# Attention rows written among the value transfers, six band loads from ScalarE's queue

## The chip, the cores and the metric

The kernel runs on one core of a Trainium2 chip. The metric is the device time of one execution in microseconds (us), lower is better. Three runs of the kernel before gave 3469.11, 3485.4 and 3498.94 us; the median is 3485.4 us.

## The reference

The input is an image batch x of 4 x 128 x 128 pixels with 128 channels, float32. Two layers follow each other, each with a residual and a group norm (32 groups) ahead of it:

```python
# layer 0: convolutional self-attention over 3x3 windows
att = softmax(einsum('bhwc,oc->bhwo', x, w_qkv) as (B, N, heads=4, 9, 9) * hd**-0.5)
v   = einsum('pij,bnpj->bnpi', w_v, patches3x3(x))        # 9 values of 128 channels per pixel
out = einsum('bhnpq,bhnqd->bhnpd', att, v)                # 9 results per pixel and head
y   = fold3x3(out)                                        # add each result to its own neighbour pixel
x   = x + einsum('bhwc,oc->bhwo', y, w_proj)
# layer 1: batch norm, signs, then a 3x3 convolution with scaled sign weights, residual
```

Layer 0 is the stage of the change. Its attention weights (324 per pixel, 36 x 9) and its nine value vectors per pixel are both computed on the chip, and each output row is the product of a band of attention weights with the values of the pixels around it.

## The kernel before, in words

After a short stage on the weights and the group statistics, layer 0 goes over the 512 image rows two at a time. Such a step is called *step s* here; there are 256 row pairs and a few steps more for filling and draining. All engines run the same sequence of steps in loops written out by hand, four steps (u = 0 to 3) to a loop body, and meet by semaphores alone. In step s:

- TensorE (PE) computes the logits (`ps_l`, L651) and the values (`ps_v`, L641) of row pair s, the projection of pair s-6 (L690), a transposition for pair s+2 (L625), and the band products of pair s-4 (`ps_y <- band, vt`, L675), in two parts. The first part comes between the second and the third group of values and waits until the bands and the value tiles of its pair are there.
- ScalarE (ACT) rounds the values to float16 (`v_s`, L734, three per step), takes the exponential of the logits (L744) between the second and the third of them, then x, the attention rows' high half (L762) and a carry (L766).
- VectorE (DVE) takes the maximum and the difference of the logits (L780, L782), the low half of the values (L807), the sum and reciprocal of the softmax (L788, L791), the residual row (L829) and the fold of the band product (`y_s`, L839). GpSimd (POOL) normalises the attention weights (`an`, L887), makes the low half of the attention rows (`a_s`, L862) and prepares the next rows of x (`xn`).

The values and the attention weights have to change their layout between being computed and being multiplied: 117 partitions hold nine values each of thirteen pixels. This is done by transfers, all issued from SyncE's queue (SP), once for every two steps, that is for four image rows; half 0 and half 1 of each buffer take turns:

- In an even step, `load_values` issues ten transfers `vt <- v_s` (L580; 234 KB each, two of them 216 KB), SBUF to SBUF. Then SP waits for the attention rows (`alo_done`) and writes them to a scratch in HBM (`a_scratch <- a_s`, L604; 648 KB).
- In the odd step after it, `load_bands` waits until that write has landed (`s_wa`, L587) and issues thirteen transfers `band <- a_scratch` (L590; 50.6 KB each, nine partitions each), which put the weights in place as a band.
- The band product of those four rows begins in the next even step, so the bands have one step to arrive and the value tiles two.

In every step SP also loads two rows of x (L570) and stores two finished rows (`x_scratch`, L610). At the beginning of a step it waits until the band product of the step before is done (`y_done`). What is issued from one queue is issued in program order: SP goes to the next transfer only when the one before has been issued.

Layer 1 (L961 and after) runs when all of layer 0 is done and takes the last 450 us or so; the change does not touch it.

Of the kernel before, what the change touches and what calls it, by code (L numbers as in the profile page):

```python
# [31 lines left out]
W = 128  # L32
# [3 lines left out]
K2 = 9  # L36
# [116 lines left out]
def build_kernel(nc, x, w_qkv, w_v, w_proj, gamma, beta, w_bin, out):  # L153
# [14 lines left out]
    def after(eng, sem, count):  # L168

        if isinstance(count, int) and count <= 0:  # L170
            return
        eng.wait_ge(sem, count)  # L172

    def place(i, u, d):

        return (u + d) % 4, i + (u + d) // 4

    with ExitStack() as ctx:
# [22 lines left out]
        with ExitStack() as l0:  # L201
# [23 lines left out]
            with ExitStack() as c:  # L225
# [37 lines left out]
                with nc.Block() as block:  # L263
                    @block.sync
                    def _(sp):
                        sp.dma_start(wq_in[0:108], w_qkv.rearrange("(a p) c -> p a c", p=108)).then_inc(s_ld[0], 16)
                        sp.dma_start(wv_in[:], w_v.rearrange("q i j -> i q j")).then_inc(s_ld[1], 16)
                        sp.dma_start(wp_in[:], w_proj).then_inc(s_ld[2], 16)
                        sp.dma_start(wb_in[:], w_bin.rearrange("a b i o -> i (a b) o")).then_inc(s_ld[3], 16)
                        sp.dma_start(gam[:], gamma.rearrange("(c a) -> c a", a=1)).then_inc(s_gb, 16)  # L270
                        sp.dma_start(bet[:], beta.rearrange("(c a) -> c a", a=1)).then_inc(s_gb, 16)
                        for k in range(4):
                            load_chunk(sp, 0, k)

                        sp.wait_ge(s_zero, 1)
                        for k in (0, WP - 1):
                            sp.dma_start(a_d[:, k, :], zero[:]).then_inc(s_pad, 16)
                        sp.wait_ge(s_pad, 32)
                        sp.wait_ge(s_gb, 32)
# [198 lines left out]
            with ExitStack() as c:  # L478
# [59 lines left out]
                def valid(i, u, d):  # L538
                    return not isinstance(i, int) or 0 <= 4 * i + u + d < NP
# [21 lines left out]
                with nc.Block() as block:  # L561
                    @block.sync
                    def _(sp):
                        def load_x(i, u, d):
                            slot, it = place(i, u, d)
                            p = 4 * i + u + d
                            if isinstance(i, int):
                                after(sp, keep_done, p - 3)
                                after(sp, t_done, p - 3)
                            sp.dma_start(x_in[:, slot], xr_v[bass.ds(2 * p, 2)].rearrange("r w c -> w r c")).then_inc(s_xl[slot], 16)  # L570

                        def load_values(i, u):
                            s = 4 * i + u
                            slot, it = place(i, u, -1)
                            half = slot // 2
                            sp.wait_ge(vlo_done, 3 * s)
                            for t in range(TILES):
                                j0, j1 = int(t == 0), JT - int(t == TILES - 1)
                                p0 = TILES * j0 + t - 1
                                sp.dma_start(vt[K2 * j0:K2 * j1, half, t].rearrange("k r c -> k (r c)"),  # L580
                                             v_s[p0:p0 + TILES * (j1 - j0 - 1) + 1:TILES, half].rearrange("j q r c -> j q (r c)")
                                             ).then_inc(s_rv[half], 16)

                        def load_bands(i, u):
                            slot, it = place(i, u, -2)
                            half = slot // 2
                            sp.wait_ge(s_wa[half], 16 * (it + 1))  # L587
                            av = a_d[half].rearrange("(j t) (q c) -> j q t c", j=JT, q=K2)
                            for j in range(JT):
                                sp.dma_start(band[K2 * j:K2 * (j + 1), half, :, j:j + 3, :].rearrange("q t m c -> q t (m c)"),  # L590
                                             av[j]).then_inc(s_ra[half], 16)

                        def step(i, u):
                            s = 4 * i + u


                            after(sp, y_done, least(i, s - 4))
                            if valid(i, u, 4):
                                load_x(i, u, 4)
                            if u % 2 == 0 and valid(i, u, -1):  # L600
                                load_values(i, u)
                                sp.wait_ge(alo_done, s)
                                half = place(i, u, -1)[0] // 2
                                sp.dma_start(a_d[half][1:W + 1], a_s[:, half].rearrange("p k r l d -> p (k r l d)")).then_inc(s_wa[half], 16)  # L604
                            if u % 2 == 1 and valid(i, u, -2):
                                load_bands(i, u)
                            if valid(i, u, -6):
                                slot, it = place(i, u, -6)
                                sp.wait_ge(x1_done, s - 5)
                                sp.dma_start(x1_d[bass.ds(2 * s - 12, 2)].rearrange("r w c -> w r c"), x1_s[:, slot]).then_inc(s_st[slot], 16)  # L610

                        run_steps(sp, step)
                        for k in range(4):
                            sp.wait_ge(s_st[k], 16 * IT)
# [109 lines left out]

                    @block.scalar
                    def _(act):
                        def values_hi(i, u, g):
                            s = 4 * i + u
                            act.wait_ge(v_done, 3 * s + g + 1)
                            if g == 0 and u % 2 == 0:  # L730
                                after(act, s_rv[u // 2], 16 * TILES * i)
                            vp = v_s[:, u // 2, 3 * g:3 * g + 3, 2 * (u % 2):2 * (u % 2) + 2].rearrange(
                                "p q r (h l d) -> p q (r h) l d", l=2, d=HD)
                            act.activation(vp[:, :, :, 0, :], ps_v[(u + g) % 2][:, 0:768].rearrange("p (q h d) -> p q h d", q=3, d=HD),  # L734
                                           ACT.Copy).then_inc(vhi_done, 1)

                        def step(i, u):
                            s = 4 * i + u
                            if valid(i, u, 0):
                                values_hi(i, u, 0)  # L740
                                values_hi(i, u, 1)
                                act.wait_ge(d_done, 2 * s + 2)
                                ep = e[:, u % 2].rearrange("p r x q -> p (r x q)")
                                act.activation(ep, ep, ACT.Exp, scale=exp_scale[:, 0:1]).then_inc(e_done, 1)  # L744
# [371 lines left out]
```

## Time and profile before

| | |
|---|---|
| median of three runs | 3485.4 us |
| profiled execution, its own time | 3486.44 us |
| span in the profile | 3484.7 us |
| busy: PE, DVE, POOL, ACT | 2853.2, 2372.5, 1914.4, 1459.3 us |
| mean granted TensorE clock | 0.925 |
| transfers of the hardware queue, share of 16 engines | 67.9% |
| PE idle ahead of the band product (L675) | 436.8 us |

All times are from one profiled execution on the one core. Busy times are of instructions; a DMA instruction appears on SP for as long as it takes to issue it, and not while its data moves. The data's movement is seen in the DMA share (the mean busy share of the core's 16 DMA engines) and in GB/s. PEclk is the granted TensorE clock, 1.00 being full speed.

### The profile page before, as it was taken

The page shows a single profiled execution, that of the slowest core. Times are in us where ns is not written, and L with a number is a line of the kernel's source. Part 1 is how long each engine was busy: PE and PEld are TensorE (multiplying, and loading weights), DVE is VectorE, ACT ScalarE, POOL GpSimd, SP SyncE. Part 2 cuts the span into 40 slices and gives each one's busy share as a digit, 9 for nine tenths or more (in the row PEclk, how much of TensorE's full clock was granted, in tenths as well). Part 3 has the DMA queues.
Part 4 walks back from the last instruction along what each step waited for, and adds up shares of the span by engine and source line. Part 5 has one row for each costly group of instructions (what it writes and reads, how often), then busy time and mean ns, then how long its engine had stood idle before and what let it go on. Part 6 is the DMA issues. An engine that isn't in the chain of part 4 may idle for free. (4 is left out here: it accounts for less than half of the span.)

```text
span 3484.7 us, 158867 instructions
## 1 busy us (share of the span) xinstructions
PE 2853.2 (82%) x64859; PEld 2591.0 (74%) x64859; DVE 2372.5 (68%) x3770; ACT 1459.3 (42%) x2220; POOL 1914.4 (55%) x2452
## 2 busy tenths in 40 slices
PE   7778788878888888878887878888888888768887
PEld 3367778877777877777877878777778777657777
DVE  9866666666666666656665656666666666569998
ACT  4454444444444444444444444444444444311121
POOL 1055655555565655556655556665555665525555
PEclk9899998999999998999998999999899999879999
DMA  6467667776777777767767777777777777636665
GB/s 240 171 166 194 180 189 196 194 192 182 187 189 194 194 193 194 194 184 191 194 187 187 192 192 196 196 188 187 191 188 195 196 194 192 187 96 176 177 176 161
DMA packets 629673, 650.85 MB, mean 187 GB/s; under 512 B 46560, under 2 KB 461220, under 8 KB 625064
## 3 DMA queue, kind: packets, MB, share of 16 engines
q1 hardware_dynamic: 629160, 642.58, 67.9%
q8 instruction: 497, 8.14, 1.0%
q14 instruction: 16, 0.13, 0.0%
HBM read 188.34 MB, written 152.06 MB: 98 GB/s over the span
## 5 line engine op out<-in xcount | busy, mean ns | idle before, releaser
L675 PE MATMUL ps_y<-band,vt 117*64 117x45 f16 (+1 forms) x40960 | 914.7, 209 | 436.8 <-issue 253.5
L675 PEld LDWEIGHTS ps_y<-band,vt 117*64 117x64 f16 x40960 | 851.8, 122 | 511.7 <-issue 288.7
L734 ACT ACTIVATE v_s<-ps_v 128x768 f16<-128x768 f32 x768 | 621.4, 809 | 1231.0 <-PE ps_v L641 1228.8
L807 DVE TENSOR_TENSOR v_s<-ps_v,v_s 128x768 f16<-128x768 f32 x768 | 721.4, 954 | 509.5 <-ACT v_s L734 507.1
L641 PE MATMUL ps_v<-wv_h,xn 128*128 128x128 f16 x9216 | 973.6, 229 | 18.3 <-issue 10.2
L641 PE MATMUL ps_v<-wv_l,xn 128*128 128x128 f16 x4608 | 876.5, 229 | 3.6 <-issue 3.5
L887 POOL TENSOR_TENSOR an<-e,ri 128x648 f32<-128x648 f32 x256 | 481.1, 1879 | 715.3 <-issue 556.5
L641 PEld LDWEIGHTS ps_v<-wv_h,xn 128*128 128x128 f16 x9216 | 780.8, 103 | 51.0 <-issue 9.4
L862 POOL TENSOR_TENSOR a_s<-an,a_s 128x648 f16<-128x648 f32 x256 | 376.0, 1469 | 393.3 <-ACT a_s L762 391.1
L641 PEld LDWEIGHTS ps_v<-wv_l,xn 128*128 128x128 f16 x4608 | 473.6, 103 | 28.4 <-issue 7.3
L780 DVE TENSOR_REDUCE mx<-ps_l 128x36 f32<-128x324 f32 x512 | 252.0, 492 | 337.8 <-PE ps_l L651 337.4
L651 PE MATMUL ps_l<-wq_h,xn 128*128 128x324 f16 x1024 | 301.2, 307 | 28.2 <-issue 18.1
L1091 POOL TENSOR_TENSOR o_s<-conv,x 128x512 f32<-128x512 f32 x128 | 202.5, 1582 | 207.4 <-DVE conv L1079 207.4
L839 DVE TENSOR_TENSOR y_s<-ps_y,carry 128x512 f32<-128x512 f32 x256 | 177.1, 692 | 177.9 <-PE ps_y L675 174.6
L690 PE MATMUL ps_m<-wp,y_s 128*128 128x128 f32 x2048 | 289.2, 285 | 5.0 <-DVE y_s L839 4.3
L1008 PE MATMUL ps_c<-wbin,xb 128*128 128x128 f16 x4512 | 274.1, 220 | 0.0
L762 ACT ACTIVATE a_s<-an 128x648 f16<-128x648 f32 x256 | 190.1, 742 | 183.2 <-POOL an L887 183.1
L782 DVE TENSOR_TENSOR e<-ps_l,mx 128x324 f32<-128x324 f32 x512 | 253.7, 495 | 17.6
L1008 PEld LDWEIGHTS ps_c<-wbin,xb 128*128 128x128 f16 x4512 | 258.6, 98 | 0.0
L690 PEld LDWEIGHTS ps_m<-wp,y_s 128*128 128x128 f32 x2048 | 253.1, 194 | 6.1 <-DVE y_s L839 4.8
L766 ACT ACTIVATE carry<-ps_y 128x512 f32<-128x512 f32 x256 | 150.9, 589 | 166.6 <-DVE y_s L839 166.2
L744 ACT ACTIVATE e<-e,exp_scale 128x648 f32<-128x648 f32 x256 | 211.7, 827 | 0.0
(179 smaller groups left out, 3383.2 us busy)
## 6 DMA issues: line engine op xcount, KB each, us to landing
vt<-v_s SPq DMA_DIRECT2D x1024, 234.0 KB
band<-a_scratch SPq DMA_DIRECT2D x1664, 50.6 KB
a_scratch<-a_s SPq DMA_DIRECT2D x128, 648.0 KB, 5.5
vt<-v_s SPq DMA_DIRECT2D x256, 216.0 KB
xc<-in_x SPq DMA_DIRECT2D x32, 1024.0 KB, 4.8
x_in<-in_x SPq DMA_DIRECT2D x256, 128.0 KB, 4.1
x_scratch<-x_s SPq DMA_DIRECT2D x256, 128.0 KB, 4.5
x<-x_scratch SPq DMA_DIRECT2D x128, 256.0 KB, 2.9
```

Of the source, the lines that this page charges most:

```text
L641: last = pe.matmul(ps_v[k][:, o:o + C], xn[:, a, row, TILES * dj:TILES * dj + W], wv[b][:, q * C:(q + 1) * C], start=n == 0, stop=n == 2)
L651: last = pe.matmul(ps_l[:, 0:LOG], xn[:, a, row, TILES:TILES + W], wq[b][:], start=n == 0, stop=n == 2)
L675: last = pe.matmul(o[:, col:col + hi - lo, r:r + 3], vt[0:KT, slot // 2, t, row, 64 * h:64 * h + 64], win[:, h, l, lo:hi, :], start=tile = ...
L690: last = pe.matmul(ps_m[:, r * C:(r + 1) * C], y_s[:, slot, a, off:off + W], wp[:, a, :], start=a == 0, stop=a == 1)
L734: act.activation(vp[:, :, :, 0, :], ps_v[(u + g) % 2][:, 0:768].rearrange("p (q h d) -> p q h d", q=3, d=HD), ACT.Copy).then_inc(vhi_done, 1)
L744: act.activation(ep, ep, ACT.Exp, scale=exp_scale[:, 0:1]).then_inc(e_done, 1)
L780: dve.tensor_reduce(mx[:, r, :], lv, AX.X, ALU.max).then_inc(mx_done, 1)
L782: dve.tensor_tensor(e[:, u % 2, r], lv, mx[:, r, :].unsqueeze(2).to_broadcast([P, NPH, K2]), ALU.subtract).then_inc(d_done, 1)
L807: dve.tensor_tensor(vp[:, :, :, 1, :], ps_v[(u + g) % 2][:, 0:768].rearrange("p (q h d) -> p q h d", q=3, d=HD), vp[:, :, :, 0, :], ALU.su ...
L862: pool.tensor_tensor(a_rows((u - 1) % 4, 1), an[:].rearrange("p r q (j c) -> p r (q j) c", c=DH), a_rows((u - 1) % 4, 0), ALU.subtract).th ...
L887: pool.tensor_tensor(an[:], e[:, u % 2].rearrange("p r x q -> p r q x"), ri[:, u % 2].unsqueeze(2).to_broadcast([P, 2, K2, NPH]), ALU.mult ...
L1008: last = pe.matmul(o, src[:, dj:dj + W], wbin[:, 3 * di + dj, :], start=di == 0 and dj == 0, stop=di == 2 and dj == 2)
```

## The change

The edit has two parts. First, the write of the attention rows to the scratch is issued after the fourth of the ten value transfers, with the same wait ahead of it, where it came behind all ten. Second, `load_bands` on SP issues seven of the thirteen band loads (those with even j), and a new `load_bands` on ACT issues the other six, in the odd step between the second `values_hi` and the exponential, behind waits for `y_done` and for the landed write. The semaphores and the number of increments that PE waits for are the same; so are the number and the sizes of all transfers.

```diff
@@ load_values (SP)
                             for t in range(TILES):
+                                if t == 4:
+                                    sp.wait_ge(alo_done, s)
+                                    sp.dma_start(a_d[half][1:W + 1], a_s[:, half].rearrange("p k r l d -> p (k r l d)")).then_inc(s_wa[half], 16)
                                 j0, j1 = int(t == 0), JT - int(t == TILES - 1)
@@ load_bands (SP)
-                            for j in range(JT):
+                            for j in range(0, JT, 2):
                                 sp.dma_start(band[K2 * j:K2 * (j + 1), half, :, j:j + 3, :].rearrange("q t m c -> q t (m c)"),
                                              av[j]).then_inc(s_ra[half], 16)
@@ step (SP)
                                 load_values(i, u)
-                                sp.wait_ge(alo_done, s)
-                                half = place(i, u, -1)[0] // 2
-                                sp.dma_start(a_d[half][1:W + 1], a_s[:, half].rearrange("p k r l d -> p (k r l d)")).then_inc(s_wa[half], 16)
@@ block.scalar (ACT)
+                        def load_bands(i, u):
+                            slot, it = place(i, u, -2)
+                            half = slot // 2
+                            act.wait_ge(s_wa[half], 16 * (it + 1))
+                            av = a_d[half].rearrange("(j t) (q c) -> j q t c", j=JT, q=K2)
+                            for j in range(1, JT, 2):
+                                act.dma_start(band[K2 * j:K2 * (j + 1), half, :, j:j + 3, :].rearrange("q t m c -> q t (m c)"),
+                                             av[j]).then_inc(s_ra[half], 16)
+
@@ step (ACT)
                                 values_hi(i, u, 0)
                                 values_hi(i, u, 1)
+                            if u % 2 == 1 and valid(i, u, -2):
+                                after(act, y_done, least(i, s - 4))
+                                load_bands(i, u)
+                            if valid(i, u, 0):
                                 act.wait_ge(d_done, 2 * s + 2)
```

How the queues stand, first on SP, in the body of the loop of layer 0 before the change: the second even step of the body and the beginning of the odd step behind it (`a_written0` is the semaphore `s_wa[0]`).

```order
L580 DMA vt<-v_s 108x1x1024 [waits vlo_done]
L580 DMA vt<-v_s 117x1x1024 x8
L580 DMA vt<-v_s 108x1x1024
L604 DMA a_scratch<-a_s 128x2592 [waits alo_done]
L610 ISA [waits x1_done]
L610 DMA x_scratch<-x_s 128x2x128
L172 REGISTER_ALU
L570 ISA [waits y_done]
L570 DMA x_in<-in_x 128x2x128
L587 ISA
L590 DMA band<-a_scratch 9x10x288 [waits a_written0]
L590 DMA band<-a_scratch 9x10x288 x12
```

The same place on SP in the changed kernel:

```order
L583 DMA vt<-v_s 117x1x1024 x3
L580 DMA a_scratch<-a_s 128x2592 [waits alo_done]
L583 DMA vt<-v_s 117x1x1024 x5
L583 DMA vt<-v_s 108x1x1024
L610 ISA [waits x1_done]
L610 DMA x_scratch<-x_s 128x2x128
L172 REGISTER_ALU
L570 ISA [waits y_done]
L570 DMA x_in<-in_x 128x2x128
L590 ISA
L593 DMA band<-a_scratch 9x10x288 [waits a_written0]
L593 DMA band<-a_scratch 9x10x288 x6
```

The write has moved ahead of six value transfers, so that these six, a store and a load of x now lie between it and the band loads that wait for it; of the thirteen band loads seven are left.

On ACT, in that odd step before the change (`v_s` is the rounding of the values, `e` the exponential):

```order
L734 ACTIVATE v_s<-ps_v 128x3x8x32 [waits v_done]
L742 ISA
L744 ACTIVATE e<-e,exp_scale 128x648 [waits d_done]
L729 REGISTER_ALU [waits x1_done,x_loaded1]
L734 ACTIVATE v_s<-ps_v 128x3x8x32 [waits v_done]
```

And in the changed kernel:

```order
L743 ACTIVATE v_s<-ps_v 128x3x8x32 [waits v_done]
L733 DMA band<-a_scratch 9x10x288 [waits a_written0,y_done]
L733 DMA band<-a_scratch 9x10x288 x5
L755 ISA
L757 ACTIVATE e<-e,exp_scale 128x648 [waits d_done]
L738 REGISTER_ALU [waits x1_done,x_loaded1]
L743 ACTIVATE v_s<-ps_v 128x3x8x32 [waits v_done]
```

Six transfers and two waits now stand on ACT ahead of the exponential in every odd step. Even steps of ACT are as they were.

## Rows read from the trace of the kernel before

**Rows 1.** Waits of PE, whole span: releaser, us in total, times, longest.
```profile
PE ps_y L675 <- issue: 253.5, 121, 7.8
PE ps_y L675 <- DMA band<-a_scratch: 182.6, 57, 8.0
```

**Rows 2.** Waits of SP's queue, whole span, same columns.
```profile
SPq L590 <- DMA a_scratch<-a_s: 252.4, 125, 4.2
```

**Rows 3.** The write of the attention rows (L604), 600 to 2600 us: ns min/median/max.
```profile
L604 SPq DMA_DIRECT2D a_scratch<-a_s x89: 523/884/1724, 620.3 to 2598.3; - x89
...
DMA to landing us min/median/max: 4.6/5.5/6.8
```

**Rows 4.** Timeline of SP over one pair of steps: start us, us, instructions.
```profile
995.74 9.89 SPq L580 DMA_DIRECT2D vt<-v_s  x10
1005.67 1.00 SPq L604 DMA_DIRECT2D a_scratch<-a_s  x1
1006.90 0.80 SPq L610 DMA_DIRECT2D x_scratch<-x_s  x1
1007.98 1.05 SPq L570 DMA_DIRECT2D x_in<-in_x  x1
1010.90 5.82 SPq L590 DMA_DIRECT2D band<-a_scratch  x13
1016.93 0.41 SPq L610 DMA_DIRECT2D x_scratch<-x_s  x1
1017.91 0.41 SPq L570 DMA_DIRECT2D x_in<-in_x  x1
1018.44 10.61 SPq L580 DMA_DIRECT2D vt<-v_s  x10
...
1034.92 4.76 SPq L590 DMA_DIRECT2D band<-a_scratch  x13
```

**Rows 5.** Issue times on SP of a band load and of a value transfer, 600 to 2600 us.
```profile
L590 SPq DMA_DIRECT2D band<-a_scratch x1157: 292/329/2303, 603.7 to 2586.2; - x193
...
L580 SPq DMA_DIRECT2D vt<-v_s x890: 797/835/2434, 610.2 to 2597.4; - x178
```

**Rows 6.** Windows over that pair; the last three columns are PEclk, DMA share, GB/s.
```profile
997.20:1007.70 10.50, 8.27 (x225) 7.63 (x222) 6.59 (x11) 5.25 (x8) 7.25 (x12) 1.00 0.78 226
1007.70:1010.40 2.70, 2.70 (x100) 2.56 (x98) 2.38 (x4) 1.41 (x2) 0.86 (x3) 1.00 0.98 338
1010.40:1011.90 1.50, 1.50 (x31) 1.46 (x24) 1.47 (x4) 0.33 (x2) 0.00 (x0) 1.00 0.26 64
1011.90:1018.00 6.10, 5.74 (x133) 5.15 (x131) 4.76 (x10) 3.62 (x7) 4.70 (x5) 1.00 0.58 112
...
1034.50:1035.90 1.40, 1.40 (x22) 1.28 (x22) 1.36 (x5) 1.30 (x2) 1.17 (x2) 1.00 0.13 30
```

**Rows 7.** Timeline of PE: the band product behind two such band loads.
```profile
1019.82 1.67 PE L675 MATMUL ps_y<-band,vt 117*64 117x39 f16 x80 [2.19 <-DMA band<-a_scratch]
...
1044.63 2.35 PE L675 MATMUL ps_y<-band,vt 117*64 117x39 f16 x80 [6.28 <-issue]
```

**Rows 8.** Windows of 1 us around the second wait; third-last column PEclk.
```profile
1042.00:1043.00 1.00, 0.00 (x0) 0.00 (x0) 0.00 (x0) 0.00 (x0) 0.98 (x1) 1.00 0.86 131
...
1045.00:1046.00 1.00, 1.00 (x46) 1.00 (x43) 0.00 (x0) 0.00 (x0) 0.00 (x0) 0.50 0.84 268
```

**Rows 9.** Timeline of POOL: the attention rows' low half, in two even steps.
```profile
994.34 1.47 POOL L862 TENSOR_TENSOR a_s<-an,a_s 128x648 f16<-128x648 f32 x1 [0.23 <-ACT a_s L762]
...
1015.80 1.47 POOL L862 TENSOR_TENSOR a_s<-an,a_s 128x648 f16<-128x648 f32 x1 [0.23 <-ACT a_s L762]
```

**Rows 10.** Timeline of ACT in an odd step.
```profile
1028.97 0.81 ACT L734 ACTIVATE v_s<-ps_v 128x768 f16<-128x768 f32 x1 [1.55 <-PE ps_v L641]
1029.67 0.83 ACT L744 ACTIVATE e<-e,exp_scale 128x648 f32<-128x648 f32 x1
```

**Rows 11.** Timelines of DVE and PE in the same odd step and just behind it.
```profile
1031.01 0.82 DVE L788 TENSOR_REDUCE sm<-e 128x72 f32<-128x648 f32 x1
...
1034.50 0.69 DVE L839 TENSOR_TENSOR y_s<-ps_y,carry 128x512 f32<-128x512 f32 x1 [1.03 <-PE ps_y L675]
...
1035.82 1.11 PE L690 MATMUL ps_m<-wp,y_s 128*128 128x128 f32 x8
```

**Rows 12.** DMA issues of the page: count, KB each, median us to landing.
```profile
band<-a_scratch SPq DMA_DIRECT2D x1664, 50.6 KB
a_scratch<-a_s SPq DMA_DIRECT2D x128, 648.0 KB, 5.5
```

## The prediction, made before the changed kernel ran

> **What bounds the kernel now.** I read the waits of TensorE first, since it is the busiest engine. Its only large waits are ahead of the band product, 253.5 us put down to issue and 182.6 to the band loads [rows 1]; PE cannot issue that product before the bands are there, so I count both as waiting for them, 436 us in all or 3.4 us for each of the 128 pairs of steps. So PE is not what sets the pace; something that delivers the bands is. How long one pair takes comes from the write of the attention rows, which is issued once per pair: from 620.3 to 2598.3 us there are 88 intervals, 22.48 us each [rows 3]. PE on its own would need 22.48 - 3.4 = 19.1 us.
>
> The timeline of SP shows the delivery [rows 4]. SP hardly stops: ten value transfers take 9.9 us to issue, the write 1.0, a store and a load of x 1.9, then a wait until 1010.90, thirteen band loads, a store and a load of x, and the next values at 1018.44. The waits of SP name that one stop: 252.4 us over 125 pairs, 2.0 us each, ahead of the band loads, for the write to land [rows 2]. The write lands 5.5 us (median) after its issue [rows 3], and the bands are not issued before.
>
> Is SP's issuing the limit, or the transfers themselves? A value transfer takes 0.835 us to issue in the median, but ten take 9.9 or 10.6, so some are held back [rows 4, 5]: the engines behind the queue are full. The windows say the same. After the first value is issued data moves without a gap until 1010.4, at DMA shares of 0.78 and 0.98, then for 1.5 us at 0.26 (in the next pair 1.4 us at 0.13), then bands at 0.58 [rows 6]. That dip is the wait for the landing as the DMA engines feel it: the 2.0 us of SP's wait is shortened by what was still queued. So I take the transfers as the bound, one train of them per pair, with one hole.
>
> Is 0.58 or 0.78 a full engine set? The rows alone leave it open, and this decides how much a second queue can give. The Trainium skill ("DMA: Bandwidth & Descriptors", the section on why a DMA increments its semaphore by 16) says that a transfer is spread over the largest number of engines up to 16 that divides the slowest dimension of both sides; worked out as an estimate from that page, nine partitions give 9 of 16 engines, a share of 0.56, and 13 groups give 13 of 16, 0.81. The trace agrees with both (0.58 and 0.78). By that rule nothing is left for the second queue to fill, and the sum would be that of the hole alone; by the rows alone it could be as much as the first rival below.
>
> **The change, part by part.**
>
> *The write moved up.* It adds and removes no transfer. It is now issued after four value transfers, some 4 us into the ten. Its attention rows are ready: the low half ends at 994.34 + 1.47 = 995.8 where values start at 995.74, and at 1017.3 where they start at 1018.44 [rows 4, 9], so the wait for them costs nothing from the fifth transfer on; the cover is 2 to 4 us. The write then lands about 4 + 5.5 = 9.5 us after the first value, and SP comes to the bands 10 + 1 + 1.9 = 13 us after it, so SP's wait goes, with 3.5 us to spare. The gain is the hole: at least what 1.4 us at 0.13 or 1.5 us at 0.26 lack to a band stretch of 0.58, which is 1.1 and 0.8 us; at most SP's whole wait, 2.0 us. I take 1.2 us, near the lower end, because the rows measure the hole directly. The transfers would then allow 22.48 - 1.2 = 21.3 us per pair. What is late next is that same train of transfers.
>
> *Seven band loads instead of thirteen on SP.* Thirteen take 4.76 us to issue [rows 4], 0.37 each, so SP gives up 2.2 us per pair. At a full train this only means that SP is held back elsewhere. I cost it at nothing, covered by the transfers, which are 21.3 us long where SP's own issuing is shorter; without that cover it is worth up to 2.2 us per pair.
>
> *Six band loads on ACT.* The trace of before has no transfer on ACT. The nearest rows are SP's: 0.37 us each, 2.2 us for six, ahead of the exponential in every odd step. The waits ahead of them should be met: ACT ends the rounding at 1029.8, 11.3 us after that pair's first value at 1018.44 [rows 4, 10], and the write lands at 9.5; `y_done` is that of an earlier step. Behind the six loads are the exponential, and then VectorE. The exponential ends at 1029.67 + 0.83 = 1030.5, the sum that reads it starts at 1031.01 (slack 0.5); the fold behind it has waited 1.0 us for PE; the projection follows the fold's end at 1035.19 by 0.6 us [rows 10, 11]. That is 2.1 us of slack in a row, so 2.2 us cost PE 0.1. If each issue has also to wait for one that SP is making at that moment, the nearest rows are a band load, 0.33 us, and a value transfer, 0.835 [rows 5]: the six then take 4.2 or 7.2 us, and PE's 19.1 us become 21.2 or 24.2. A gain below nothing I exclude, as the loads are only added to ACT. I take a value between the lower two, since at that time SP has come near the end of its value issues: about 3.2 us, of which 1.1 reach PE, 20.2 us per pair.
>
> **The sum.** The transfers need 21.3 us, PE 20.2. PE's need varies from pair to pair by more than that difference (the two waits shown are 2.19 and 6.28 us [rows 7]), and the longer of the two counts each time; for this I add 0.2. So 21.5 us, a gain of 1.0 us per pair, 128 pairs [rows 12], 128 us. The profiled execution took 3486.4 us, 1 us over the median of 3485.4. 3486 - 128 = **3358 us**. PE's wait would fall from 3.4 to about 1.3 to 2.4 us per pair. PE also gets back its clock: the granted clock is 1.00 just ahead of the end of the long wait, and 0.50, the lower level of 1.2 GHz, while the product behind it runs [rows 7, 8]. That is in PE's time, not in the transfers', so it shortens nothing as long as these are the bound.
>
> **Rivals.**
>
> 1. *The engines have room, and a second queue fills it* (20%). For: the share is 0.58 in the band stretch [rows 6]. Against: value issues are held back [rows 5]. If the transfers shrink so that PE is the bound, the pair takes between 19.1 + 0.1 and 20.5 us, a gain of 2.0 to 3.3, 3230 to 3066 us; the middle of it 3150.
>
> 2. *ScalarE is held up* (17%). The six issues stand in ACT's order and wait each for SP's current transfer. It decides from the point where they take over 2.1 + (22.48 - 19.1) = 5.5 us per odd step, 0.9 each. At a value transfer each, 24.2 us per pair, 1.7 more than now: 3486 + 128 x 1.7 = 3704 us, slower than before. The Trainium skill ("Perfetto Trace Analysis", DMA Instruction — HWDGE) says that the block that generates descriptors is locked for one sequencer at a time. No row before the change can show it, as only SP issues there. For it speaks that SP's issues are long and held back; against it, that at this time, 1029.8, SP has just issued the last of its values (1018.44 + 10.61) [rows 4].
>
> 3. *The hole closes in one place and opens in another* (13%): the bands come from two queues, PE waits for the later, and ACT issues its six only when its own order allows, 11 us after the first value. If these land as late as the thirteen do now, the pair keeps its 22.3 to 22.5 us: 3460 to 3490 us. That the change doesn't do what it says, because the attention rows are late and SP waits for them ahead of the fifth value, gives the same; [rows 9] speak against it.
>
> My forecast has the other 50%, with a range of its own of 3256 to 3435 us: from a hole of 2.0 us less the 0.2 for the variation (1.8 x 128 = 230) down to a hole of 0.8 us less that 0.2 and another 0.2 of ACT's delay that the transfers do not cover (0.4 x 128 = 51).
>
> **Range and chances.** Half of rival 1 and the far half of rival 2 may be left out: 3200 to 3540 us. Measurement tells about 1% from no change, 35 us. Faster by over 1%, below 3451: the forecast and rival 1, 70%. Within 1%: rival 3, 13%. Slower by over 1%: rival 2, 17%.
>
> **What would show it.** The write of the attention rows comes at intervals of 21.5 us where it now has 22.48. SP's wait ahead of the band loads is gone, below 0.3 us per pair, and the windows have no stretch of 1.4 us with a share under 0.3. The rows of ACT's own transfers show 0.33 to 0.5 us each: at 0.9 and more rival 2 holds, and then DVE's wait for the exponential and ACT's idle time grow while PE's wait for bands vanishes. If value transfers are no more held back (the ten take under 9 us), rival 1 holds. PE's waits ahead of the band product fall from 436 to about 170 to 300 us, and the mean granted clock rises above 0.925. The forecast is wrong if the bands take longer to move when two queues feed them than the 6 to 7 us of now, or if ACT waits for the write to land.

## The result: 3150.55 us, and the profile after

The changed kernel takes 3150.55 us in the median of 4 runs (3128.32 to 3161.51), the kernel before 3487.19 us in the runs beside it. The ratio is 0.9031, with a 95% interval of 0.8961 to 0.91. The forecast was 3358 us with a range of 3200 to 3540, so the direction was right, the size less than half of what came, and the time outside the range. It is the time of rival 1 (3150 us), but, as shown below, not by the mechanism that rival 1 names.

The profiled execution took 3160.86 us (span 3159.0), 325.6 us less than the one of before. Here is its page where it differs: the queues with their packets, megabytes and share of the 16 engines (q10 is the new one, ACT's), and the issues of the band loads.

```profile
PE 2753.9 (87%) x64859; PEld 2476.2 (78%) x64859; DVE 2358.8 (75%) x3770; ACT 1457.1 (46%) x2220; POOL 1915.8 (61%) x2452
...
q1 hardware_dynamic: 553128, 602.74, 64.7%
q10 hardware_dynamic: 76032, 39.84, 5.2%
...
band<-a_scratch SPq DMA_DIRECT2D x896, 50.6 KB
band<-a_scratch ACTq DMA_DIRECT2D x768, 50.6 KB
```

About 12% of the packets now go by the second queue; who waits for whom is more telling. These are the waits of PE and of SP's queue over the span (us, times, longest), to be set beside [rows 1] and [rows 2]:

```profile
PE ps_v L641 <- POOL xn L893: 76.7, 104, 2.6
...
PE ps_m L690 <- DVE y_s L852: 65.4, 73, 2.3
PE ps_y L675 <- issue: 50.5, 65, 2.6
...
PE ps_y L675 <- DMA band<-a_scratch: 2.2, 3, 1.1
```

```profile
SPq L570 <- PE ps_y L675: 104.9, 87, 3.1
...
SPq L583 <- DVE v_s L820: 50.7, 70, 9.5
```

PE's 436 us ahead of the band product have shrunk to about 54, of which 2.2 are put down to a band load. SP's 252.4 us for the landing of the write are gone; instead SP now waits for PE. PE waits for POOL and for DVE's fold. PE's busy time is 99 us less for the same matmuls (2853.2 before), as the mean granted clock went from 0.925 to 0.978. The issue rows of the write and of ACT's six loads, 600 to 2600 us (ns min/median/max, first and last start), answer to [rows 3, 5]:

```profile
L580 SPq DMA_DIRECT2D a_scratch<-a_s x101: 532/1180/1341, 601.1 to 2595.8; - x101
...
DMA to landing us min/median/max: 4.8/5.9/6.9
...
L733 ACTq DMA_DIRECT2D band<-a_scratch x600: 271/358/1882, 610.3 to 2588.2; - x150
```

100 intervals in 1994.7 us are 19.95 us per pair, 2.53 less than the 22.48 of before; 128 x 2.53 = 324 us, which is the whole difference. All periods below are worked out in this way. In the timeline of SP (compare [rows 4]) the band loads follow the load of x by 0.1 us, where there was a wait of 1.9; the timeline of ACT shows the price, an exponential that starts 2.9 us after its first load:

```profile
1000.53 7.76 SPq L583 DMA_DIRECT2D vt<-v_s  x6
1008.60 0.40 SPq L610 DMA_DIRECT2D x_scratch<-x_s  x1
1009.27 0.84 SPq L570 DMA_DIRECT2D x_in<-in_x  x1
1010.23 2.67 SPq L593 DMA_DIRECT2D band<-a_scratch  x7
```

```profile
1008.86 2.80 ACTq L733 DMA_DIRECT2D band<-a_scratch  x6
1011.78 0.84 ACT L757 ACTIVATE e<-e,exp_scale 128x648 f32<-128x648 f32 x1 [2.17 <-issue]
```

DVE waits for this exponential once per pair (us, times, longest), where the kernel before had one such wait of 1.2 us in all:

```profile
DVE sm L801 <- ACT e L757: 207.0, 128, 3.5
```

### The profile page after: what moved, and what is told of

It reads as the page before. It is cut to its first block and busy times, and to the rows that moved or that the text cites. A ratio compares the mean times of both kernels' runs of the same rounds, so it can differ in the third digit from the quotient of the medians.

```text
span 3159.0 us, 158994 instructions
## 1 busy us (share of the span) xinstructions
PE 2753.9 (87%) x64859; PEld 2476.2 (78%) x64859; DVE 2358.8 (75%) x3770; ACT 1457.1 (46%) x2220; POOL 1915.8 (61%) x2452
## 5 line engine op out<-in xcount | busy, mean ns | idle before, releaser
L641 PE MATMUL ps_v<-wv_h,xn 128*128 128x128 f16 x9216 | 915.4, 221 | 102.1 <-POOL xn L893 76.7
L675 PE MATMUL ps_y<-band,vt 117*64 117x45 f16 (+1 forms) x40960 | 869.5, 204 | 54.1 <-issue 50.5
L675 PEld LDWEIGHTS ps_y<-band,vt 117*64 117x64 f16 x40960 | 805.9, 117 | 120.5 <-issue 63.1
L641 PEld LDWEIGHTS ps_v<-wv_h,xn 128*128 128x128 f16 x9216 | 741.1, 99 | 147.8 <-POOL xn L893 81.0
L641 PE MATMUL ps_v<-wv_l,xn 128*128 128x128 f16 x4608 | 822.6, 220 | 10.5 <-issue 10.5
L641 PEld LDWEIGHTS ps_v<-wv_l,xn 128*128 128x128 f16 x4608 | 454.5, 99 | 31.5 <-issue 10.0
L801 DVE TENSOR_REDUCE sm<-e 128x72 f32<-128x648 f32 x256 | 210.7, 823 | 207.0 <-ACT e L757 207.0
L690 PE MATMUL ps_m<-wp,y_s 128*128 128x128 f32 x2048 | 293.7, 287 | 68.6 <-DVE y_s L852 65.4
```

The lines of the kernel that those rows point to most:

```text
L641: last = pe.matmul(ps_v[k][:, o:o + C], xn[:, a, row, TILES * dj:TILES * dj + W], wv[b][:, q * C:(q + 1) * C], start=n == 0, stop=n == 2)
L675: last = pe.matmul(o[:, col:col + hi - lo, r:r + 3], vt[0:KT, slot // 2, t, row, 64 * h:64 * h + 64], win[:, h, l, lo:hi, :], start=tile = ...
L690: last = pe.matmul(ps_m[:, r * C:(r + 1) * C], y_s[:, slot, a, off:off + W], wp[:, a, :], start=a == 0, stop=a == 1)
```

## Experiments

The result left several readings of one pair of steps. Theory A: the transfers bound it, and two queues make band loads move faster. Theory B (later F): SP's own issuing and waiting bound it. Theory C: band loads are slow where they read what has only just been written. Theory D: their order matters. Theory E: they are slow where the queue has run dry, that is, where nothing issued before them is still moving. Theory G: A's bound without A's faster queue. An issue is called *held back* here where it takes longer than the same transfer usually does. Ratios are to the kernel before, run beside each version.

### Each half of the change alone

The write moved up, all band loads on SP:

```diff
-                            for j in range(0, JT, 2):      # SP
+                            for j in range(JT):
-                            if u % 2 == 1 and valid(i, u, -2):   # ACT
-                                after(act, y_done, least(i, s - 4))
-                                load_bands(i, u)
```

> Only the write of the attention rows is moved up; all thirteen band loads stay on SP in their old order. Theory A (the transfers bound the pair, and the two queues make the band loads move faster): only the hole of 1.2 us goes, the pair takes 21.3 us, some 3335 us in all, and the band stretch still moves about 112 GB/s at a share of 0.58. Theory B (SP's own issuing and waiting bound the pair): SP loses its wait of 2.0 us, 20.5 us per pair, about 3232 us. Theory C (band loads are slow because they read what has only just been written): the bands move at the 188 GB/s of the changed kernel also from one queue, and the time comes near that kernel's, under 3200 us.

Measured: 3280.48 us, ratio 0.9433 (0.9397 to 0.9469). The write's rows give 95 intervals and 20.88 us per pair:

```profile
L580 SPq DMA_DIRECT2D a_scratch<-a_s x96: 529/1220/2029, 600.4 to 2583.7; - x96
```

So the write alone is worth 201 us, 1.6 us per pair, between what A and B said. A window of 3.5 us in which SP issues nothing but band loads is to be compared with one of the kernel before (the last three columns are PEclk, DMA share, GB/s); first this kernel, then before:

```profile
1012.50:1016.00 3.50, 3.50 (x106) 3.22 (x104) 2.10 (x5) 2.73 (x5) 3.13 (x3) 1.00 0.60 146
```

```profile
1012.50:1016.50 4.00, 4.00 (x102) 3.71 (x97) 2.87 (x6) 2.36 (x6) 3.28 (x3) 1.00 0.62 108
```

Not all of it is band data: by the packets' sizes the band rows are 126 of the 146 GB/s, beside a load of x that is still moving, and 104 of the 108. The packets of 576 bytes, which are the band loads, show the difference over all pairs from 600 to 2600 us: one takes 49 ns in the median in the kernel before, 29 with the write alone moved and 29 in the changed kernel. From the first to the last of a pair's band packets it is 7.0, 6.3 and 6.4 us in the mean. So the loads are faster on one queue too, and the second queue does not shorten their stretch any further: Theory A's second half has fallen.

The six loads on ACT, the write where it was:

```diff
-                                if t == 4:                 # in load_values
-                                    sp.wait_ge(alo_done, s)
-                                    sp.dma_start(a_d[half]..., a_s[:, half]...).then_inc(s_wa[half], 16)
+                                sp.wait_ge(alo_done, s)    # behind load_values
+                                sp.dma_start(a_d[half]..., a_s[:, half]...).then_inc(s_wa[half], 16)
```

> Only the six band loads are moved to ACT; the write of the attention rows stays behind the ten value transfers. Theory A: the hole stays, but the band loads move at about 188 GB/s instead of 112, which takes some 2 to 3 us off the 7 us of the band stretch: 20 to 20.5 us per pair, 3170 to 3230 us, unless ACT waits for the write to land. Theory B: 2.2 us of issuing go, 20.3 us per pair, 3205 us, and the rate of the band stretch stays what it was. Theory C: the loads still read right behind the write, so they stay at 112 GB/s and the gain is small. In all three ACT may wait for the write to land, since it reaches its loads 11 us after the first value and the write lands at 15: that would delay the exponential and take back most of the gain.

Measured: 3380.65 us, 0.9714 (0.9671 to 0.9757); 21.7 us per pair. Waits of PE, of ACT and of SP's queue:

```profile
PE ps_m L690 <- DVE y_s L852: 240.0, 117, 4.1
```

```profile
ACT e L757 <- issue: 357.1, 100, 6.6
...
ACT e L757 <- PE ps_y L675: 116.2, 27, 5.0
```

```profile
SPq L590 <- DMA a_scratch<-a_s: 235.5, 123, 3.9
```

SP still waits 1.8 us per pair, and now ACT waits for the write too, in front of the exponential (473 us for it in all, 263 in the changed kernel); PE gets this back as a wait for the fold. Much of what SP saves in issuing it now spends waiting for DVE's values (168.8 us, 33.6 before). The time is above what A (3170 to 3230 us) and B (3205) gave; the delay on ACT that the expectation named came. The two halves alone give 201 + 101 = 302 us, together 337: the early write also spares ACT its wait.

### What makes band loads fast or slow

Even loads first, then odd, on SP alone (`for j in (*range(0, JT, 2), *range(1, JT, 2))`), and the changed kernel with the loads split 0 to 6 and 7 to 12:

> The write is moved up, all thirteen band loads are on SP, but in the order 0, 2, 4, ... 12, 1, 3, ... 11, so that neighbouring loads do not go to neighbouring groups of nine partitions. If the order is what makes the band loads faster (theory D), this runs like the changed kernel, 3150 to 3200 us, at 188 GB/s in the band stretch. By theory A it runs like the kernel with only the write moved, about 3335 us at 112 GB/s; by theory B too, at 3232 us.

> The changed kernel with the band loads split otherwise: SP issues 0 to 6, ACT 7 to 12, so the two queues work on loads that lie far apart. Theories A, B and C: the same as the changed kernel, 3150 us within 1%. Theory D (it matters that the two queues work on neighbouring loads, or that each queue steps by two): slower, with band loads at 112 GB/s.

Measured: 3274.13 us, 0.9411 (0.9376 to 0.9446), and 3136.95 us, 0.9009 (0.8963 to 0.9056). Neither differs from its neighbour (0.9433 and 0.9031) by more than the intervals. Theory D has fallen.

The kernel before, with band loads from rows that were written once at the start:

```diff
-                            av = a_d[half].rearrange("(j t) (q c) -> j q t c", j=JT, q=K2)
+                            av = a_z[half].rearrange("(j t) (q c) -> j q t c", j=JT, q=K2)
```

> The kernel before, in its old order and on one queue, except that the thirteen band loads read from a second scratch of zeros that was written once at the start (so the attention weights are left out; all waits, sizes and numbers of transfers are as before, the write of the rows among them). Theory C (band loads are slow where they read rows that have only just been written): the band loads now move at 170 GB/s and more at once behind the landing, the band stretch shrinks, and the pair takes less than 22.4 us; how much less is the price of the rate alone, at most the 1 us or so that the stretch can shrink before SP's own issuing limits it, so 3340 to 3450 us. If the rate depends on something else, such as how full the queue is when the loads start (theory E, since here as in the kernel before the queue has run dry), the stretch stays at about 112 GB/s and the time at 3485 us.

Measured: 3475.16 us, 0.9976 (0.9949 to 1.0003). A window of band loads alone:

```profile
1011.50:1015.50 4.00, 4.00 (x116) 3.72 (x114) 3.84 (x8) 1.57 (x3) 1.82 (x1) 1.00 0.63 102
```

Slow as before, from rows as old as the kernel; a packet of 576 bytes takes 48 ns in the median. Theory C has fallen in its first form. Then the write early, but SP made to wait for a transfer of 512 bytes ahead of the band loads:

```diff
+                            sp.dma_start(junk_d[half], bet_d).then_inc(s_wa[half], 16)
-                            sp.wait_ge(s_wa[half], 16 * (it + 1))
+                            sp.wait_ge(s_wa[half], 32 * (it + 1))
```

> The write is moved up and SP issues all thirteen band loads, as in the kernel with the write alone, but ahead of them SP also issues a transfer of 512 bytes, HBM to HBM, and waits until it has landed; it goes in behind the values and the load of x, so the queue has run dry when the band loads start, while the attention rows have landed long before. Theory E (band packets are slow after the queue has run dry): packets near the 49 ns and the band stretch near the 112 GB/s of the kernel before, and about 2 to 3 us more per pair than 20.9, so 3480 to 3620 us. If what makes them slow is instead that a write of 648 KB to HBM has only just landed (theory C in its second form), the packets stay near 29 ns and the stretch is short, and only the wait is paid, 2 us per pair, 3480 to 3560 us.

Measured: 3648.1 us, 1.0466 (1.0402 to 1.0529). The wait of SP's queue, and two windows, the wait and the band loads behind it:

```profile
SPq L596 <- DMA junk<-in_L_conv_beta: 292.8, 128, 3.5
```

```profile
1006.50:1010.00 3.50, 3.50 (x123) 3.30 (x116) 3.43 (x7) 1.92 (x4) 0.68 (x1) 1.00 0.20 55
1010.40:1015.00 4.60, 3.56 (x49) 3.22 (x46) 3.38 (x7) 2.93 (x5) 4.05 (x6) 1.00 0.56 106
```

The rows had landed long before, and the loads are slow again, at 106 GB/s and 48 ns for a packet in the median. So it is the queue's running dry in front of them, as theory E says, that goes with the low rate, and not a large write that has just landed. The time lies beyond what either theory gave (3480 to 3620 and to 3560 us). Why an empty queue should leave the loads slow for all of the next 6 us is not settled. It costs little here: SP's wait is 2.3 us per pair and the extra issue 0.57 in the median, and the pair is 23.6 us, 2.8 more than 20.9; nothing is left for the rate.

### Is it SP's instructions or the data?

Thirteen loads issued, of which six move one tile of ten; and the six left out altogether:

```diff
+                                n = TILES if j % 2 == 0 else 1       # in load_bands, all 13 on SP
-                                sp.dma_start(band[K2 * j:K2 * (j + 1), half, :, j:j + 3, :]...,
+                                sp.dma_start(band[K2 * j:K2 * (j + 1), half, 0:n, j:j + 3, :]...,
-                                             av[j]).then_inc(s_ra[half], 16)
+                                             av[j][:, 0:n]).then_inc(s_ra[half], 16)
```

```diff
-                pe.wait_ge(s_ra[slot // 2], 16 * JT * (it + 1))     # 7 on SP, none on ACT
+                pe.wait_ge(s_ra[slot // 2], 16 * 7 * (it + 1))
```

> The write is moved up and SP issues all thirteen band loads, but the six of odd index load one tile of ten (9 of 90 rows of 576 bytes; the rest of the band there stays zero). SP issues as many instructions as with the write alone moved, and 273 KB less is moved per pair. Theory F (issuing on SP bounds): 20.9 us per pair, about 3280 us, less only by what a smaller load is quicker to issue. Theory G (the transfers bound): like the kernel with seven loads only, under 3100 us.

> The write is moved up, SP issues its seven band loads, and the other six are left out altogether (the band keeps zeros there, and PE waits for seven). This leaves PE's own chain without ACT's issues: theory F (SP's issuing was what bounded the kernel with the write alone moved) and theory G (its transfers did) both give 18.2 to 19.2 us per pair, 2940 to 3070 us; what it lies under the changed kernel is the price of the six issues on ACT.

Measured: 3256.74 us, 0.9333 (0.9284 to 0.9383), and 3028.28 us, 0.8689 (0.8646 to 0.8732). The write's rows, six small first, then six left out:

```profile
L580 SPq DMA_DIRECT2D a_scratch<-a_s x96: 529/1184/2017, 617.3 to 2591.0; - x96
```

```profile
L580 SPq DMA_DIRECT2D a_scratch<-a_s x105: 529/1230/2145, 617.4 to 2582.1; - x105
```

20.78 and 18.89 us per pair. Taking 90% of the data out of six loads gives 0.10 us; taking their instructions away gives 1.89 more. The band loads' data is nearly free, and their issuing is not: six at the 0.37 us from start to start [rows 4] are 2.2 us. It is the small loads that tell F from G (3280 us against under 3100); for the loads left out both gave the same. Theory F holds for the band loads.

For the values the question is open until their data is halved (two of four rows moved, as many packets):

```diff
-                                sp.dma_start(vt[K2 * j0:K2 * j1, half, t]...,
-                                             v_s[p0:..., half]...)
+                                sp.dma_start(vt[K2 * j0:K2 * j1, half, t, 0:2]...,
+                                             v_s[p0:..., half, :, 0:2]...)
```

> The kernel with the write alone moved up, but each value transfer moves two of the four rows (1024 bytes in place of 2048, as many packets and as many instructions; the other two rows' values stay zero). It asks what the value transfers' data costs, which the prediction took for the bound. Theory F (SP's issuing bounds, at 0.86 us for a value transfer whatever its data, with 0.17 us each of being held back by the transfers): the issues fall from 1.03 to 0.86 us in the mean, 1.7 us per pair, 19.2 us, about 3070 us. Theory G (the train of transfers bounds, 20.9 us per pair of which 10 are values): the ten take half of that, and the pair would fall until PE bounds it, 18.5 to 19 us, with value issues well under 0.86 us. If neither holds the data back, the time stays at 3280 us.

Measured: 3002.34 us, 0.8642 (0.8596 to 0.8689), 18.7 us per pair. The issue rows of the values and of the write:

```profile
L583 SPq DMA_DIRECT2D vt<-v_s x1051: 797/829/2431, 599.1 to 2567.2; - x176
...
L580 SPq DMA_DIRECT2D a_scratch<-a_s x105: 527/539/1980, 612.6 to 2561.3; - x105
```

The time is the one that theory G gave (18.5 to 19 us per pair; F gave 19.2), but G's sign, value issues well under 0.86 us, did not come: the shortest stays at 0.797 us whatever the data, the median is 0.829. What falls is the time that SP is held back: in the mean over all value issues from 400 to 2850 us, 1.03 us with the write alone moved and 0.89 here, 1.4 us per pair, and the write among them from 1.15 to 0.69 us in the mean. With the stores and loads of x, all of SP's issues take 18.45 us per pair there and 16.07 here; 0.3 of these 2.4 us come back as waits, and 2.1 is the whole gain. So the values' data does reach the period, but through SP, whose issues are held back less. In both kernels SP goes from issue to issue: its pauses of over 0.3 us add up to 0.3 and 0.6 us per pair, against 1.9 in the changed kernel.

One account of SP's time then fits every version in which SP is busy, to 0.2 us:

| version | worked out from 20.88 | measured |
|---|---|---|
| before | + 2.0 wait - 0.5 less held back = 22.4 | 22.48 |
| small transfer to wait for | + 2.3 wait + 0.6 issue = 23.8 | 23.6 |
| seven loads, none on ACT | - 2.2 = 18.7 | 18.89 |
| changed kernel | - 2.2 + 1.1 more waits of SP for PE and DVE = 19.8 | 19.95 |

(The 0.5 is ten value issues of 0.975 us in the mean before and 1.03 behind the move. The 1.1 is what SP's waits ahead of L570, L583, L576, L609 and L610 exceed those with the write alone moved, which has 35.3 us ahead of L583 already: 146 us by 128 pairs. The waits are read from the same traces, so this is an account of where SP's time goes, not a forecast.)

### What the six issues cost on ACT

The changed kernel and the one with the same seven loads and nothing on ACT are 1.06 us per pair apart. Four other versions of ACT's part, where the changed kernel has six loads ahead of the exponential:

- first: six loads behind `xf`, ahead of `a_s`
- second: four loads (1, 4, 7, 10) in the same place, nine on SP
- third: six loads directly behind the exponential
- fourth: four loads directly behind the exponential, nine on SP

> The changed kernel with ACT's six band loads moved from ahead of the exponential to behind xf, ahead of the attention rows' high half, where ACT waits 1.4 us a step for POOL. If ACT's issuing in front of the exponential is what PE's remaining waits (POOL's xn and the fold, 142 us) come from, these fall and the time comes to 3080 to 3120 us. If the loads then come too late for the next even step, PE waits for the bands again and the time stays at 3150 or rises.

> The changed kernel with four band loads on ACT (1, 4, 7, 10) and nine on SP, ahead of the exponential as in the change. SP's issuing (theory F) takes 2 x 0.37 = 0.7 us more than in the changed kernel and PE's chain gets back about as much. If PE with ACT's six issues is what bounds the changed kernel at 19.9 us a pair, this takes 19.4 to 19.7 us, 3090 to 3130 us; if SP's issuing still bounds it, 20.2 us and more, over 3180 us.

> The changed kernel with ACT's six band loads directly behind the exponential instead of ahead of it. If the late exponential is the price of the change (DVE waits 207 us for it), DVE's wait goes, the third rounding of the values comes 2 us later instead, and PE's waits for the fold and for POOL fall: 3080 to 3130 us. If the late rounding costs as much, 3150 us as now.

> Four band loads on ACT, directly behind the exponential, nine on SP. If both steps help, this is the fastest version, 3050 to 3100 us; if SP's issuing is near the bound, it equals the version with four loads ahead of the exponential.

Measured: 3192.44 us, 0.9169 (0.9121 to 0.9217); 3140.55 us, 0.9003 (0.8936 to 0.907); 3105.0 us, 0.8926 (0.887 to 0.8982); 3133.53 us, 0.8993 (0.8947 to 0.904). Behind xf the loads come too late; PE's waits for the bands are back:

```profile
PE ps_y L675 <- issue: 152.6, 142, 3.2
...
PE ps_y L675 <- DMA band<-a_scratch: 56.9, 47, 5.8
```

With four, the time is that of the changed kernel within the intervals, in either place: SP's pauses of over 0.3 us fall from 1.9 to 0.6 and 0.7 us per pair, so SP's two more issues take what is gained on ACT. Six loads directly behind the exponential are better, and the best of the four. That place was also run with contiguous halves (`range(7)` on SP, `range(7, JT)` on ACT), beside the changed kernel itself:

> ACT's six band loads behind the exponential, and split in two contiguous halves (SP 0 to 6, ACT 7 to 12). The two steps together were each near nothing or faster alone (0.9009 against 0.9031 for the halves, 0.8926 for the place behind the exponential). If both are real, 0.888 or so, 3090 us; if only the place counts, 0.8926 again.

> The changed kernel once more, on the same chip and in the same call as the version with the loads behind the exponential, so that the two can be compared: 0.903 times the kernel before, 3150 us.

Measured: 3076.44 us, 0.8842 (0.8803 to 0.8882), against 3150.98 us, 0.9061 (0.903 to 0.9092). This version beats both kernels, the changed one by 2.4%, with 19.3 us per pair. DVE waits 1.2 us in all for the exponential (207.0 in the changed kernel). PE's wait for the fold has shrunk from 65.4 to 7.2 us and that for POOL from 76.7 to 11.1, while its waits ahead of the band product have grown, from about 54 to about 97 us:

```profile
PE ps_y L675 <- issue: 85.9, 111, 2.9
...
PE ps_v L641 <- POOL xn L893: 11.1, 21, 2.6
PE ps_y L675 <- DMA band<-a_scratch: 10.9, 13, 3.3
```

The place is what counts: with the same halves, 0.9009 (0.8963 to 0.9056) ahead of the exponential and 0.8842 (0.8803 to 0.8882) behind it. The halves have not been shown to be worth anything by themselves: 0.9009 against 0.9031 ahead of the exponential, 0.8842 against 0.8926 behind it, with overlapping intervals.

## Why the prediction was wrong, by its own steps

- **That PE was not the bound and waited for the bands**, 3.4 us per pair: right. These 436 us fell to about 54.
- **"Is SP's issuing the limit, or the transfers themselves?"** This step failed. Value issues of 0.84 us that took 9.9 us for ten were read as full engines behind the queue, and from that the whole pair as one train of transfers. Being held back was real (1.4 us per pair of value issues go with half of the values' data), but it is one term of SP's time, not the period. The train idea made every saved instruction on SP worth nothing; the kernels with six small loads and with six left out show the reverse for the bands, 0.10 us for 90% of their data and 1.89 for their instructions.
- **The write moved up**: taken as 1.2 us, between 0.8 and 2.0; alone it gave 1.6. The hole in the DMA share was the wrong measure and SP's wait of 2.0 less 0.5 more of being held back the right one. The wait for the attention rows did cost nothing, and SP's wait for the landing went, as said.
- **"I cost it at nothing, covered by the transfers"**, seven loads instead of thirteen on SP: this is the term that carried the error. It is worth 2.0 us (20.88 to 18.89), the 2.2 us that the same paragraph named for the case without cover.
- **Six loads on ACT**: 1.1 us were to reach PE. The changed kernel is 1.06 us per pair over the one without ACT's loads, by the route that was named, a late exponential (DVE waits 207.0 us for it), then the fold and POOL's rows. The issues take 0.358 us in the median and 2.8 us for the six, between the 2.2 us for six and the 3.2 that were taken. By the prediction's own slack of 2.1 us, 2.8 would have cost PE 0.7; that 1.06 came so near the 1.1 is in part luck. Its waits were met once the write was early; in the version with a late write they were not.
- **The sum** took PE at 20.2 and the transfers at 21.3 us. Measured are 19.95, set by PE's chain, with the late exponential in it, and SP in turn: the gain was 2.5 us per pair in place of 1.0. That is 1.6 for the write and 2.0 for SP's instructions, less 1.1 for ACT's. PE's own 19.1 us were too high as well: the kernel with seven loads takes 18.89. The prediction named the clock and gave it no term; PE's busy time fell by 99 us, 0.8 us per pair.
- **Rival 1** gave the time, with room in the engines that a second queue fills. Its mechanism is not what happened: the band loads became faster on one queue as well, and their data hardly mattered. The sign that the prediction gave for it, ten value issues in under 9 us, did not come either: a value issue took 1.03 us in the mean, over 10 us for ten. What it shared with the truth is that PE's chain came to set the pace in part. That its time was met is luck.
- **Rival 2** did not come: ACT's issues took 0.358 us in the median, and 36 of 600 were over 0.9. By the Trainium skill ("Perfetto Trace Analysis", DMA Instruction — HWDGE) only one sequencer at a time has the block that generates descriptors. With SP issuing beside it a load of ACT's took those 0.358 us against 0.330 on SP, 0.43 in the mean and 1.88 at most: if that turn-taking is in these times, it costs hundredths of a microsecond most times; no run here separates it. **Rival 3** did not come in the changed kernel, where PE's waits ahead of the band product fell to about 54 us; the kernel with the loads behind xf shows it in a mild form.
- **The engine count of the Trainium skill** ("DMA: Bandwidth & Descriptors", the section on the increment by 16) fitted the shares, 9 of 16 and 13 of 16 (0.58 and 0.78 measured). That the engines used were busy decided nothing: a busy share is not a rate, and the same packets took 49 ns in the median behind a dry queue and 29 otherwise.

What stays open is why band loads are slower after a dry queue.

## What to carry to other kernels

When a queue's own timeline shows instruction behind instruction with hardly any idle time, try the issuing engine as the bound first and make the sum there: each issue at its start-to-start time, each wait, and how long it is held back. Long issues alone don't tell which it is; the test that told them apart was to shrink a transfer but keep its instruction, and then to take the instruction away. A write that something waits for belongs as early in the queue as its data allows, with unrelated issues behind it to cover the landing, and loads given to a compute engine belong behind the work that the slowest chain is waiting for, here behind the exponential and not ahead of it.

## What the runs showed of the hardware

- Issuing took about as long whatever the bytes: a value transfer (108 or 117 rows) had a shortest issue of 0.797 us with 2048 and with 1024 bytes per row. In the kernel with six small loads a band load of 90 rows of 576 bytes took 0.318 us in the median and one of nine rows 0.327.
- SP's issues are held back less when less data is queued: a value issue took 1.03 us in the mean with 234 KB each (the write alone moved) and 0.89 with half of that.
- Packets of 576-byte rows took 48 to 49 ns in the median when their loads were issued to a queue that had run dry (rows just written in the kernel before, rows as old as the kernel, and rows that had landed long before), and 29 ns with other transfers still in it, on one queue (the write alone moved) as on two (the changed kernel).
- The same load issued from ACT beside a busy SP took 0.358 us in the median, 0.43 in the mean, 1.88 at most.
